# A mixture of 64 experts: the combine weights of expert pairs 4 to 31 brought to the partitions by DMA instead of a matmul

## The chip, the cores and the metric

One core of one Trainium2 chip runs the whole kernel as one program. The metric is the time of one execution on the device in microseconds (us); lower is better. All data are float32; matmuls that need full precision are done as three products of rounded halves ("hi" and "lo").

## The reference: what is computed

A two-layer decoder on 512 tokens (2 x 256) of width 128: local attention, cross attention, a mixture of 64 experts, causal attention, masked cross attention, a mixture of 8 experts, each followed by a layer norm. The change touches the 64 experts alone:

```python
shared = silu(x @ sg_w.T) * (x @ su_w.T) @ sd_w.T
scores = sigmoid(x @ gate_w.T) + gate_bias          # T x 64
# best 4 of 8 groups, then best 6 experts, weights normalised
comb   = zeros((T, E)).at[arange(T)[:, None], topk_i].add(topk_w)
h      = silu(einsum('th,eih->eti', x, eg_w)) * einsum('th,eih->eti', x, eu_w)
routed = einsum('eti,ehi,te->th', h, ed_w, comb)
```

An expert has 64 hidden units, so two experts (a pair) fill the 128 partitions: 32 pairs, all computed for all tokens, and `comb` sets the weight of each (most are zero).

## The kernel before, in words

The engines' programs are written out by hand; every order between engines is a semaphore. Stage 2 (the 64 experts) treats the shared expert as pair -1 and then pairs 0 to 31. A pair p uses slot p % 4 of the weight buffers (`raw`, `whi`, `wlo`) and parity p % 2 of the PSUM banks (gate in bank par, up in bank 2 + par, combine weights and then h in bank 4 + par, the running sum of all pairs in bank 6).

What one pair costs each engine:

- SP (the DMA queue): `load_pair` (L791) loads 128 x 512 floats, 256 KB: gate, up and down weights in columns 0 to 383, and in columns 384 to 511 a 0/1 matrix that picks the pair's two experts. It waits until `pair_lo` of pair p - 4 has freed the slot.
- ACT: `pair_h_hi` (L840) rounds h of pair p; `pair_hi` (L845) rounds the raw weights of pair p + 3 as soon as the down product of pair p - 1 has freed the slot (the wait on `s_d`); `pair_silu` (L850) for pair p + 2.
- POOL: `pair_lo` (L815), what the rounding lost, for pair p + 3. For pairs 3 to 10 a step that packs keys of a later stage stands between each two of them (`k4_pool`, L487 and L491, in turn), then one long step on the values (`v4_pool`, L511), and only then pair 11.
- PE: `pair_down` of pair p (3 matmuls of 512 columns, L258 to L260), `pair_spread` of pair p + 2 (1 matmul, L950: the 0/1 matrix times the transposed combine weights `combT`, which leaves each token's weight on each of the 64 partitions of its expert), `pair_gate_up` of pair p + 3 (6 matmuls). `pair_gate_up` waits for `pair_lo` of its pair.
- DVE: `pair_h_lo` of pair p (L904), `pair_h` of pair p + 1 (L895: bank 4 + par times h, in place), `pair_h1` of pair p + 2 (L890: silu(gate) times up, into the SBUF tile `h1`).

PE, ACT and DVE run pairs 0 to 27 in a loop of four pairs a turn and the last four written out. Ahead of the loop: the top-k on DVE ends in `comb` (semaphore `s_c2`); DVE splits it into `combhl` (`s_comb`); PE transposes that (L984), does the down product of the shared expert, and waits for ACT's copy `combT` (L869); then `pair_spread(0)`, seven matmuls of `hold_clock` on an unused bank, `pair_spread(1)`. Behind the loop ACT copies the sum (L884) and the layer norm follows. SP's next loads are the head weights of stage 3 (L1063), and POOL splits five of these (`stage3_early_pool`) before its own step of the norm.

Lines to follow: L790 to L801 (SP), L813 to L832 (POOL), L834 to L885 (ACT), L887 to L939 (DVE), L941 to L1010 (PE). Lines L258 to L260 are the three matmuls of the helper `three`, used by gate, up and down alike.

Of the kernel before, what the change touches and what calls it, by code (L numbers as in the profile page):

```python
# [28 lines left out]
T = NB * S  # L29
# [34 lines left out]
    return sum(n for _, n in pack)  # L64


def build(nc, packs, rows, bproj, maskin, pairs_w, heads_w, up_w, down_w, out):
    with ExitStack() as ctx:
        early = ExitStack()
        early_last = ExitStack()  # L70
# [6 lines left out]
        def sb(name, shape, dt=F32, stack=ctx):  # L77
            return stack.enter_context(nc.sbuf_tensor(name, shape, dt))
# [763 lines left out]
        def pair_hi(act, slot, turn):  # L842

            act.wait_ge(s_gu[slot], turn * 16 + 16)
            act.activation(whi[:, slot, :], raw[:, slot, :], ACT.Copy).then_inc(s_whi, 1)  # L845

        def pair_silu(act, p, par):
            act.wait_ge(s_pg, p + 2)
            act.wait_ge(s_h1, p)
            act.activation(sg[:, par, :], psum[:, par, :], ACT.Silu).then_inc(s_silu, 1)  # L850

        def stage2_early_scalar(act):
            for p in range(-1, 3):
                pair_hi(act, p % 4, 0)

        def stage2_scalar(act):
            act.wait_ge(s_lg, 1)
            act.activation(score[:], psum[:, 5, 0:TT * E0].rearrange("p (t e) -> p t e", t=TT), ACT.Tanh,
                           scale=0.5).then_inc(s_th, 1)
            act.wait_ge(s_pg, 1)  # L860
            act.activation(sg[:, 1, :], psum[:, 1, :], ACT.Silu).then_inc(s_silu, 1)
            pair_h_hi(act, -1, 1)
            pair_silu(act, 0, 0)
            v4_scalar(act)
            for n in range(4, 8):
                k4_scalar(act, n, (4, 6)[n % 2])
            pair_silu(act, 1, 1)
            act.wait_ge(s_cT, 1)
            act.activation(combT[:], psum[:, 4, :], ACT.Copy).then_inc(s_combT, 1)  # L869
            with act.Fori(0, LOOPS) as it:  # L870
                for j in range(4):
                    pair_h_hi(act, it * 4 + j, j % 2)
                    act.wait_ge(s_d, it * 4 + j + 1)
                    pair_hi(act, (j + 3) % 4, it + 1)
                    pair_silu(act, it * 4 + j + 2, j % 2)
            for p in range(NP - 4, NP):
                pair_h_hi(act, p, p % 2)
# [80 lines left out]
        def stage2_tensor(pe):  # L958
# [28 lines left out]
            pe.wait_ge(s_combT, 1)  # L987
            pair_spread(pe, 0, 0, 0)
            hold_clock(pe, 5, 7)
            pair_spread(pe, 1, 1, 1)  # L990

            with pe.Fori(0, LOOPS) as it:
                for j in range(4):
                    pair_down(pe, it * 4 + j, j, j % 2)
                    pair_spread(pe, it * 4 + j + 2, (j + 2) % 4, j % 2)
                    pair_gate_up(pe, it * 4 + j + 3, (j + 3) % 4, (j + 1) % 2)
            for p in range(NP - 4, NP):
                pair_down(pe, p, p % 4, p % 2, last=p == NP - 1)
                if p + 2 < NP:
                    pair_spread(pe, p + 2, (p + 2) % 4, p % 2)  # L1000
# [953 lines left out]
```

## Time and profile before

| | us |
|---|---|
| median of 3 runs (lowest, highest) | 372.66 (371.87, 374.47) |
| the profiled execution | 370.17 |
| its span, first to last instruction | 368.1 |
| around the span | 2.1 |
| PE busy in the span | 340.5 (92%) |
| DVE, ACT, POOL busy | 222.0, 195.7, 131.7 |
| granted TensorE clock, mean over the span | 0.993 of full speed |

Times in the rows are microseconds from the start of the span. PE is TensorE's matmuls, PEld its weight loads (beside the matmuls), DVE VectorE, ACT ScalarE, POOL GpSimd, SP the engine that issues the DMAs. A matmul's row lasts longer than the distance to the next one, because matmuls are pipelined: the distance between two starts is what one costs. The same holds in a smaller measure for DVE and ACT.

### The profile page before, as it was taken

How to read it: one execution, taken by the hardware profiler on the slowest of the kernel's cores; microseconds unless marked ns; L12 is line 12 of the kernel's file. 1: busy time of each engine (PE TensorE's matmuls, PEld its weight loads, DVE VectorE, ACT ScalarE, POOL GpSimd, SP SyncE). 2: the span in 40 equal slices, each digit the busy share in tenths (PEclk: the TensorE clock that was granted, in tenths of full speed). 3: DMA queues.
4: the chain of work that ended last, by engine and by line, in shares of the span. 5: the costliest groups of instructions: out<-in, count | busy, mean ns of one | idle time of the engine just before them, and what ended most of it. 6: DMA issues, size and time to landing. Idle time of an engine off the chain costs nothing.

```text
span 368.1 us, 6280 instructions
## 1 busy us (share of the span) xinstructions
PE 340.5 (92%) x2109; PEld 248.9 (68%) x2109; DVE 222.0 (60%) x474; ACT 195.7 (53%) x435; POOL 131.7 (36%) x155
## 2 busy tenths in 40 slices
PE   5688999999899999899999999999888999999994
PEld 4445857578688887676777777654344467898993
DVE  1838656788688888434876666588887316212125
ACT  2167546667577776253654451447676734634430
POOL 1022444079744446630356543270000006253401
PEclk9999999999999999899999999999999999999999
DMA  7800300024333453000000000300000001112201
GB/s 201 338 0 3 92 22 3 0 63 115 108 101 103 120 145 133 1 0 0 2 3 0 2 1 2 109 8 0 3 2 0 2 2 30 60 57 85 87 28 30
DMA packets 10087, 18.92 MB, mean 51 GB/s; under 512 B 1096, under 2 KB 3024, under 8 KB 9936
## 3 DMA queue, kind: packets, MB, share of 16 engines
q1 hardware_dynamic: 10064, 18.61, 16.6%
q8 instruction: 14, 0.23, 0.3%
q14 instruction: 9, 0.07, 0.1%
HBM read 18.35 MB, written 0.26 MB: 51 GB/s over the span
## 4 chain that ended last, share of the span: by engine, by line
PE 76%; DVE 13%; ACT 4%; issue 4%; POOL 2%; DMA 1%; POOLq 0%; ACTq 0%; DVEq 0%
PE psum L258 9%; PE psum L260 9%; PE psum L259 9%; PE psum L1682 7%; DVE max L1548 5%; PE psum L1429 4%; PE psum L192 3%; PE psum L1182 3%; PE psum L1138 3%; PE psum L1169 3%; PE psum L1377 3%; PE psum L950 2%; PE psum L1156 1%; PE psum L1133 1%; PE psum L253 1%
## 5 line engine op out<-in xcount | busy, mean ns | idle before, releaser
L815 POOL TENSOR_TENSOR pair_lo<-pair_raw,pair_hi 128x384 fp32r<-128x384 f32 x33 | 33.3, 1016 | 53.3 <-ACT pair_hi L845 53.1
L1524 ACT ACTIVATE exp<-psum 128x512 f32<-128x512 f32 x64 | 34.7, 595 | 14.3 <-PE psum L1377 9.4
L258 PE MATMUL psum<-xh,pair_hi 128*128 128x512 f32 x98 | 40.1, 409 | 1.7 <-POOL pair_lo L815 1.6
L260 PE MATMUL psum<-xl,pair_hi 128*128 128x512 f32 x98 | 39.0, 398 | 0.0
L259 PE MATMUL psum<-xh,pair_lo 128*128 128x512 f32 x98 | 38.7, 395 | 0.0
L1548 DVE TENSOR_REDUCE max<-psum 128x2 f32<-128x1024 f32 x32 | 37.3, 1218 | 2.0 <-PE psum L1360 2.0
L216 POOL TENSOR_TENSOR rstd<-vare,minus_half 128x4 f32<-128x4 f32 x5 | 5.1, 1019 | 76.9 <-DVE vare L203 67.3
L1726 ACT ACTIVATE expert_hidden<-psum,expert_up_bias 128x512 f32<-128x512 f32 x32 | 21.2, 692 | 18.6 <-PE psum L260 18.4
L890 DVE TENSOR_TENSOR h_unweighted<-psum,silu_gate 128x512 f32<-128x512 f32 x32 | 22.1, 691 | 14.2 <-ACT silu_gate L850 7.3
L1075 POOL TENSOR_TENSOR probs<-probs,prob_sums_inverse 128x512 f32<-128x512 f32 x16 | 16.7, 1041 | 38.9 <-DVE prob_sums_inverse L1259 38.9
L1750 DVE SCALAR_TENSOR_TENSOR experts_summed<-psum,comb,experts_summed 128x128 f32<-128x128 f32 x28 | 7.9, 344 | 37.2 <-PE psum L1682 37.2
L192 PE MATMUL psum<-k_packed,identr 128*128 128x512 f32 x101 | 29.9, 426 | 0.0
L1216 ACT ACTIVATE probs<-psum,minus_max 128x256 f32<-128x256 f32 x32 | 14.9, 472 | 23.7 <-DVE minus_max L1253 23.7
L1682 PEld LDWEIGHTS psum<-expert_down_raw,expert_hidden 128*128 128x128 f32 x224 | 26.1, 192 | 0.6
L1682 PE MATMUL psum<-expert_down_raw,expert_hidden 128*128 128x128 f32 x224 | 26.1, 275 | 0.0
L850 ACT ACTIVATE silu_gate<-psum 128x512 f32<-128x512 f32 x32 | 19.2, 599 | 12.3 <-PE psum L260 12.3
L845 ACT ACTIVATE pair_hi<-pair_raw 128x512 fp32r<-128x512 f32 x33 | 20.5, 632 | 7.7 <-PE psum L260 7.7
L904 DVE TENSOR_TENSOR h_lo<-psum,h_hi 128x512 fp32r<-128x512 f32 x33 | 22.5, 682 | 1.4 <-ACT h_hi L840 1.3
L1377 PEld LDWEIGHTS psum<-q_packed_with_max,k_packed 32*128 32x128 f32 x124 | 12.8, 182 | 15.6 <-issue 8.8
L258 PEld LDWEIGHTS psum<-xh,pair_hi 128*128 128x128 f32 x98 | 18.4, 188 | 7.1 <-issue 2.7
L895 DVE TENSOR_TENSOR psum<-psum,h_unweighted 128x512 f32<-128x512 f32 x32 | 22.1, 690 | 1.9 <-PE psum L950 1.9
L192 PEld LDWEIGHTS psum<-k_packed,identr 128*128 128x128 f32 x101 | 18.7, 199 | 5.9 <-issue 2.7
(313 smaller groups left out, 808.6 us busy)
## 6 DMA issues: line engine op xcount, KB each, us to landing
pair_raw<-pairs_w SPq DMA_DIRECT2D x33, 256.0 KB, 2.6
expert_up_raw<-up_w SPq DMA_DIRECT2D x8, 258.0 KB, 2.7
expert_down_raw<-down_w SPq DMA_DIRECT2D x8, 256.0 KB, 2.6
head_w_raw<-heads_w SPq DMA_DIRECT2D x8, 192.0 KB, 4.2
pk_cross<-pack_cross SPq DMA_DIRECT2D x1, 1026.5 KB, 8.8
pk_masked<-pack_masked SPq DMA_DIRECT2D x1, 646.5 KB, 10.0
pk_heads<-pack_heads SPq DMA_DIRECT2D x1, 577.0 KB, 9.6
pk_front<-pack_front SPq DMA_DIRECT2D x1, 448.0 KB, 3.2
```

Of the source, the lines that this page charges most:

```text
L192: pe.matmul(psum[:, bank, :], identr[:], KX[:, 0, 0:512], start=True, stop=True)
L258: pe.matmul(out_, wh, ah, start=start, stop=False, skip_group_check=skip)
L259: pe.matmul(out_, wl, ah, start=False, stop=False, skip_group_check=skip)
L260: return pe.matmul(out_, wh, al, start=False, stop=stop, skip_group_check=skip)
L815: pool.tensor_tensor(wlo[:, slot, :], raw[:, slot, 0:384], whi[:, slot, 0:384].bitcast(F32), ALU.subtract).then_inc(s_wlo, 1)
L890: dve.tensor_tensor(h1[:, par, :], psum[:, 2 + par, :], sg[:, par, :], ALU.mult).then_inc(s_h1, 1)
L895: dve.tensor_tensor(psum[:, 4 + par, :], psum[:, 4 + par, :], h1[:, par, :], ALU.mult).then_inc(s_h, 1)
L904: dve.tensor_tensor(hlo[:, par, :], psum[:, 4 + par, :], hhi[:, par, :].bitcast(F32), ALU.subtract).then_inc(s_hlo, 1)
L1377: ins = pe.matmul(psum[:, KBANK[(n - n % 4 + j) % 3], a * S:a * S + S], KX[r, t, k:k + 128], Qx[r, t, b * S:b * S + S], start=True, stop=True)
L1524: act.activation(P4[:, n % PS4, :], psum[:, KBANK[n % 3], :], ACT.Exp, scale=SCALE4).then_inc(s_xe, 1)
L1548: dve.tensor_reduce(rows[:, 2 * pair:2 * pair + 2, ROW_MAX], psum[:, 2 * (m % 2):2 * (m % 2) + 2, :], AX, ALU.max).then_inc(s_xm, 1)
L1682: ins = pe.matmul(psum[:, 4 + par, i * 128:i * 128 + 128], hT[:, par, c, i * 128:i * 128 + 128], dnr[:, par, c * D:c * D + D], start=c == ...
```

## The change

The transposed combine weights are made a second time as a plain float32 tile of 64 experts x 512 tokens (`c32`: four more transposes on PE into bank 5, and an ACT copy ahead of that of `combT`). SP stores it to a DRAM scratch tensor, waits for the store, and from pair 4 on loads for each pair the two rows of its experts, each repeated over 64 partitions (`load_spread`: two DMAs, 128 x 2 KB in all, into one of four slots of the new tile `wsp`). The matmul `pair_spread` and the rounding of the 0/1 columns are left out for pairs 4 to 31, and their weight loads shrink to 384 columns. DVE's `pair_h1_psum` now writes h into PSUM bank 4 + par, and `pair_h_weighted` multiplies it there by `wsp`. The loops lose one turn of four pairs, which is written out ahead of them. SP's order in the loop: weights of pair p + 5, wait for h of pair p, combine weights of pair p + 4. The core of the diff:

```diff
+        wsp = sb("weights_spread", [128, 4, T], stack=hidden)
+        c32 = sb("combine_T_f32", [E0, T], stack=hidden)
...
+        s_wsp = [sem(f"weights_spread_{i}") for i in range(4)]
+        s_wt = sem("weights_T_stored")
+        LOOPS = (NP - 8) // 4
...
+        def load_pair_weights(sp, p, slot):
+
+            sp.dma_start(raw[:, slot, 0:384], pairs_w[p + 1, :, 0:384]).then_inc(s_gu[slot], 16)
+
+        def load_spread(sp, p, slot):
+            for a in range(2):
+                sp.dma_start(wsp[a * I0:a * I0 + I0, slot, :],
+                             weights_t[2 * p + a, :, :].broadcast_to([I0, T])).then_inc(s_wsp[slot], 16)
+
         def stage2_sync(sp):
             for p in range(-1, 3):
                 load_pair(sp, p, p % 4)
-            with sp.Fori(0, LOOPS) as it:
+            sp.wait_ge(s_wlo, 1)
+            load_pair(sp, 3, 3)
+            for p in range(4, 7):
+                sp.wait_ge(s_wlo, p - 2)
+                load_pair_weights(sp, p, p % 4)
+            sp.wait_ge(s_combT, 1)
+            sp.dma_start(weights_t.rearrange("e o t -> e (o t)"), c32[:]).then_inc(s_wt, 16)
+            sp.wait_ge(s_wt, 16)
+            for p in range(4, 8):
+                load_spread(sp, p, p % 4)
+            for p in range(7, 9):
+                sp.wait_ge(s_wlo, p - 2)
+                load_pair_weights(sp, p, p % 4)
+            with sp.Fori(0, LOOPS - 1) as it:
                 for j in range(4):
-                    sp.wait_ge(s_wlo, it * 4 + j + 1)
-                    load_pair(sp, it * 4 + j + 3, (j + 3) % 4)
-            sp.wait_ge(s_wlo, NP - 3)
-            load_pair(sp, NP - 1, (NP - 1) % 4)
+                    sp.wait_ge(s_wlo, it * 4 + j + 7)
+                    load_pair_weights(sp, it * 4 + j + 9, (j + 1) % 4)
+                    sp.wait_ge(s_h, it * 4 + j + 5)
+                    load_spread(sp, it * 4 + j + 8, j)
...
         def pair_hi(act, slot, turn):
 
             act.wait_ge(s_gu[slot], turn * 16 + 16)
+            act.activation(whi[:, slot, 0:384], raw[:, slot, 0:384], ACT.Copy).then_inc(s_whi, 1)
...
             act.wait_ge(s_cT, 1)
+            act.activation(c32[:], psum[0:E0, 5, :], ACT.Copy).then_inc(s_combT, 1)
+            act.wait_ge(s_cT, 2)
             act.activation(combT[:], psum[:, 4, :], ACT.Copy).then_inc(s_combT, 1)
...
+        def pair_h1_psum(dve, p, par):
+
+            dve.wait_ge(s_silu, p + 2)
+            dve.wait_ge(s_pu, p + 2)
+            dve.wait_ge(s_hlo, p)
+            dve.tensor_tensor(psum[:, 4 + par, :], psum[:, 2 + par, :], sg[:, par, :], ALU.mult).then_inc(s_h1, 1)
+
+        def pair_h_weighted(dve, p, par, slot, turn):
+            dve.wait_ge(s_wsp[slot], turn * 32 + 32)
+            dve.wait_ge(s_h1, p + 2)
+            dve.tensor_tensor(psum[:, 4 + par, :], psum[:, 4 + par, :], wsp[:, slot, :], ALU.mult).then_inc(s_h, 1)
...
             with dve.Fori(0, LOOPS) as it:
                 for j in range(4):
-                    pair_h_lo(dve, it * 4 + j, j % 2)
-                    pair_h(dve, it * 4 + j + 1, (j + 1) % 2)
-                    pair_h1(dve, it * 4 + j + 2, j % 2)
+                    pair_h_lo(dve, it * 4 + j + 4, j % 2)
+                    pair_h_weighted(dve, it * 4 + j + 5, (j + 1) % 2, (j + 1) % 4, it + (j + 1) // 4)
+                    pair_h1_psum(dve, it * 4 + j + 6, j % 2)
...
             pe.wait_ge(s_k4a, 8)
+            pe.wait_ge(s_c2, 1)
+            for i in range(TT):
+                ins = pe.transpose(psum[0:E0, 5, i * 128:i * 128 + 128], comb[:, i, :], ident)
+            ins.then_inc(s_cT, 1)
             pe.wait_ge(s_comb, 1)
...
+            for p in range(4):
+                pair_down(pe, p, p, p % 2)
+                if p < 2:
+                    pair_spread(pe, p + 2, p + 2, p % 2)
+                pair_gate_up(pe, p + 3, (p + 3) % 4, (p + 1) % 2)
             with pe.Fori(0, LOOPS) as it:
                 for j in range(4):
-                    pair_down(pe, it * 4 + j, j, j % 2)
-                    pair_spread(pe, it * 4 + j + 2, (j + 2) % 4, j % 2)
-                    pair_gate_up(pe, it * 4 + j + 3, (j + 3) % 4, (j + 1) % 2)
+                    pair_down(pe, it * 4 + j + 4, j, j % 2)
+                    pair_gate_up(pe, it * 4 + j + 7, (j + 3) % 4, (j + 1) % 2)
```

## Rows read from the trace of the kernel before

**Rows 1.** Busy time by stretch; the last three: PE clock, DMA share, GB/s.
```profile
97.50:146.50 49.00, 48.97 (x210) 39.40 (x210) 38.56 (x62) 34.87 (x61) 22.96 (x24) 1.00 0.43 124
```

**Rows 2.** PE in order of time: start, us, engine, line, operation [idle before].
```profile
97.53 0.50 PE L258 MATMUL psum<-xh,pair_hi 128*128 128x512 f32 x1 [1.65 <-POOL pair_lo L815]
...
101.38 0.39 PE L258 MATMUL psum<-h_hi,pair_hi 128*128 128x512 f32 x1
...
102.07 0.39 PE L950 MATMUL psum<-comb_T,pair_hi 128*128 128x512 f32 x1
...
103.70 0.39 PE L258 MATMUL psum<-h_hi,pair_hi 128*128 128x512 f32 x1
```

**Rows 3.** Groups of PE by line, 97.5 to 146.5 us: busy, mean ns.
```profile
L950 PE MATMUL psum<-comb_T,pair_hi 128*128 128x512 f32 x21 | 8.2, 393 | 0.0
```

**Rows 4.** DVE in order of time, columns as in rows 2.
```profile
75.90 0.69 DVE L895 TENSOR_TENSOR psum<-psum,h_unweighted 128x512 f32<-128x512 f32 x1
...
77.86 0.69 DVE L895 TENSOR_TENSOR psum<-psum,h_unweighted 128x512 f32<-128x512 f32 x1
...
101.65 0.69 DVE L890 TENSOR_TENSOR h_unweighted<-psum,silu_gate 128x512 f32<-128x512 f32 x1 [0.43 <-PE psum L260]
```

**Rows 5.** ACT in order of time.
```profile
102.27 0.63 ACT L845 ACTIVATE pair_hi<-pair_raw 128x512 fp32r<-128x512 f32 x1 [0.30 <-PE psum L260]
```

**Rows 6.** POOL in order of time.
```profile
75.85 1.02 POOL L815 TENSOR_TENSOR pair_lo<-pair_raw,pair_hi 128x384 fp32r<-128x384 f32 x1 [16.01 <-ACT pair_hi L845]
...
82.50 1.02 POOL L815 TENSOR_TENSOR pair_lo<-pair_raw,pair_hi 128x384 fp32r<-128x384 f32 x1 [0.30 <-ACT pair_hi L845]
...
87.16 1.02 POOL L815 TENSOR_TENSOR pair_lo<-pair_raw,pair_hi 128x384 fp32r<-128x384 f32 x1 [0.28 <-ACT pair_hi L845]
...
91.81 1.02 POOL L815 TENSOR_TENSOR pair_lo<-pair_raw,pair_hi 128x384 fp32r<-128x384 f32 x1 [0.37 <-ACT pair_hi L845]
...
94.05 2.40 POOL L511 TENSOR_TENSOR v_packed<-P,rowb 128x1024 f32<-128x1024 f32 x1
96.39 1.98 POOL L815 TENSOR_TENSOR pair_lo<-pair_raw,pair_hi 128x384 fp32r<-128x384 f32 x2
...
102.98 1.02 POOL L815 TENSOR_TENSOR pair_lo<-pair_raw,pair_hi 128x384 fp32r<-128x384 f32 x1 [1.31 <-ACT pair_hi L845]
```

**Rows 7.** Waits from 76 to 146 us: total us, times, longest.
```profile
PE psum L258 <- POOL pair_lo L815: 1.6, 1, 1.6
```

**Rows 8.** All engines in order of time, ahead of the loop.
```profile
72.11 0.60 PE L984 MATMUL psum<-pk_ident,comb_hi_lo 128*128 128x128 f32 x4
...
72.74 0.60 ACT L869 ACTIVATE comb_T<-psum 128x512 fp32r<-128x512 f32 x1 [1.94 <-PE psum L984]
...
73.39 0.50 PE L950 MATMUL psum<-comb_T,pair_hi 128*128 128x512 f32 x1
```

**Rows 9.** All engines in order of time, the end of the experts.
```profile
146.27 0.40 PE L950 MATMUL psum<-comb_T,pair_hi 128*128 128x512 f32 x1
...
147.06 0.69 DVE L895 TENSOR_TENSOR psum<-psum,h_unweighted 128x512 f32<-128x512 f32 x1
```

**Rows 10.** Busy time by stretch, as rows 1.
```profile
5.00:8.00 3.00, 3.00 (x15) 2.91 (x14) 1.19 (x2) 0.81 (x2) 0.00 (x0) 1.00 0.99 182
136.00:137.00 1.00, 1.00 (x6) 0.78 (x5) 0.57 (x2) 0.94 (x2) 0.57 (x1) 1.00 0.94 341
```

**Rows 11.** DMA issues: count, KB each, us to landing.
```profile
pair_raw<-pairs_w SPq DMA_DIRECT2D x33, 256.0 KB, 2.6
...
rowb<-rows SPq DMA_DIRECT2D x1, 352.0 KB, 6.2
out<-x_tok SPq DMA_DIRECT2D x2, 128.0 KB, 1.8
...
maskb<-mask_in SPq DMA_DIRECT2D x1, 128.0 KB, 7.2
```

**Rows 12.** SP's DMA issues in order of time.
```profile
134.87 3.66 SPq L1063 DMA_DIRECT2D head_w_raw<-heads_w  x8
```

More of the change, by code:

```diff
@@ L64, in width, with build @@
     return sum(n for _, n in pack)
-def build(nc, packs, rows, bproj, maskin, pairs_w, heads_w, up_w, down_w, out):
+def build(nc, packs, rows, bproj, maskin, pairs_w, heads_w, up_w, down_w, weights_t, out):
     with ExitStack() as ctx:
@@ L752, in build @@
         s_combT = sem("combine_weights_T_copied")
-        LOOPS = (NP - 4) // 4
+        s_wsp = [sem(f"weights_spread_{i}") for i in range(4)]
+        s_wt = sem("weights_T_stored")
+        LOOPS = (NP - 8) // 4
         def bc(ap, n):
@@ L795, in stage2_sync @@
                 load_pair(sp, p, p % 4)
-            with sp.Fori(0, LOOPS) as it:
-                for j in range(4):
-                    sp.wait_ge(s_wlo, it * 4 + j + 1)
-                    load_pair(sp, it * 4 + j + 3, (j + 3) % 4)
-            sp.wait_ge(s_wlo, NP - 3)
-            load_pair(sp, NP - 1, (NP - 1) % 4)
+            sp.wait_ge(s_wlo, 1)
[12 more added lines that the diff above has]
+            with sp.Fori(0, LOOPS - 1) as it:
+                for j in range(4):
+                    sp.wait_ge(s_wlo, it * 4 + j + 7)
+                    load_pair_weights(sp, it * 4 + j + 9, (j + 1) % 4)
+                    sp.wait_ge(s_h, it * 4 + j + 5)
+                    load_spread(sp, it * 4 + j + 8, j)
+            for p in range(NP - 8, NP - 4):
+                if p + 5 < NP:
+                    sp.wait_ge(s_wlo, p + 3)
+                    load_pair_weights(sp, p + 5, (p + 5) % 4)
+                sp.wait_ge(s_h, p + 1)
+                load_spread(sp, p + 4, p % 4)
         def constants_pool(pool):
@@ L825, in stage2_pool @@
             v4_pool(pool)
-            with pool.Fori(0, LOOPS - 3) as it:
+            with pool.Fori(0, LOOPS - 2) as it:
                 for j in range(4):
                     pair_lo(pool, it * 4 + j + 11, (j + 3) % 4)
-            for p in range(4 * LOOPS - 1, NP):
+            for p in range(NP - 5, NP):
                 pair_lo(pool, p, p % 4)
@@ L844, in pair_hi, with pair_hi_spread @@
             act.wait_ge(s_gu[slot], turn * 16 + 16)
+            act.activation(whi[:, slot, 0:384], raw[:, slot, 0:384], ACT.Copy).then_inc(s_whi, 1)
+        def pair_hi_spread(act, slot, turn):
+            act.wait_ge(s_gu[slot], turn * 16 + 16)
             act.activation(whi[:, slot, :], raw[:, slot, :], ACT.Copy).then_inc(s_whi, 1)
@@ L853, in stage2_early_scalar @@
             for p in range(-1, 3):
-                pair_hi(act, p % 4, 0)
+                pair_hi_spread(act, p % 4, 0)
         def stage2_scalar(act):
@@ L868, in stage2_scalar @@
             act.wait_ge(s_cT, 1)
+            act.activation(c32[:], psum[0:E0, 5, :], ACT.Copy).then_inc(s_combT, 1)
+            act.wait_ge(s_cT, 2)
             act.activation(combT[:], psum[:, 4, :], ACT.Copy).then_inc(s_combT, 1)
+            for p in range(4):
+                pair_h_hi(act, p, p % 2)
+                act.wait_ge(s_d, p + 1)
+                if p == 0:
+                    pair_hi_spread(act, 3, 1)
+                else:
+                    pair_hi(act, (p + 3) % 4, 1)
+                pair_silu(act, p + 2, p % 2)
             with act.Fori(0, LOOPS) as it:
                 for j in range(4):
[L872 to L875, printed above, removed]
+                    pair_h_hi(act, it * 4 + j + 4, j % 2)
+                    act.wait_ge(s_d, it * 4 + j + 5)
+                    pair_hi(act, (j + 3) % 4, it + 2)
+                    pair_silu(act, it * 4 + j + 6, j % 2)
             for p in range(NP - 4, NP):
+                act.wait_ge(s_d, p)
                 pair_h_hi(act, p, p % 2)
@@ L926, in stage2_vector @@
             pair_h(dve, 0, 0)
+            for p in range(2):
+                pair_h_lo(dve, p, p % 2)
+                pair_h(dve, p + 1, (p + 1) % 2)
+                pair_h1(dve, p + 2, p % 2)
+            pair_h_lo(dve, 2, 0)
+            pair_h(dve, 3, 1)
+            pair_h1_psum(dve, 4, 0)
+            pair_h_lo(dve, 3, 1)
+            pair_h_weighted(dve, 4, 0, 0, 0)
+            pair_h1_psum(dve, 5, 1)
             with dve.Fori(0, LOOPS) as it:
                 for j in range(4):
-                    pair_h_lo(dve, it * 4 + j, j % 2)
-                    pair_h(dve, it * 4 + j + 1, (j + 1) % 2)
-                    pair_h1(dve, it * 4 + j + 2, j % 2)
+                    pair_h_lo(dve, it * 4 + j + 4, j % 2)
+                    pair_h_weighted(dve, it * 4 + j + 5, (j + 1) % 2, (j + 1) % 4, it + (j + 1) // 4)
+                    pair_h1_psum(dve, it * 4 + j + 6, j % 2)
             for p in range(NP - 4, NP):
@@ L934, in stage2_vector @@
                 if p + 1 < NP:
-                    pair_h(dve, p + 1, (p + 1) % 2)
+                    pair_h_weighted(dve, p + 1, (p + 1) % 2, (p + 1) % 4, (p - 3) // 4)
                 if p + 2 < NP:
-                    pair_h1(dve, p + 2, p % 2)
+                    pair_h1_psum(dve, p + 2, p % 2)
             norm_vector(dve, 2)
@@ L986, in stage2_tensor @@
             pair_down(pe, -1, 3, 1, first=True)
-            pe.wait_ge(s_combT, 1)
+            pe.wait_ge(s_combT, 2)
             pair_spread(pe, 0, 0, 0)
@@ L990, in stage2_tensor @@
             pair_spread(pe, 1, 1, 1)
+            for p in range(4):
+                pair_down(pe, p, p, p % 2)
+                if p < 2:
+                    pair_spread(pe, p + 2, p + 2, p % 2)
+                pair_gate_up(pe, p + 3, (p + 3) % 4, (p + 1) % 2)
             with pe.Fori(0, LOOPS) as it:
                 for j in range(4):
-                    pair_down(pe, it * 4 + j, j, j % 2)
-                    pair_spread(pe, it * 4 + j + 2, (j + 2) % 4, j % 2)
-                    pair_gate_up(pe, it * 4 + j + 3, (j + 3) % 4, (j + 1) % 2)
+                    pair_down(pe, it * 4 + j + 4, j, j % 2)
+                    pair_gate_up(pe, it * 4 + j + 7, (j + 3) % 4, (j + 1) % 2)
             for p in range(NP - 4, NP):
                 pair_down(pe, p, p % 4, p % 2, last=p == NP - 1)
-                if p + 2 < NP:
-                    pair_spread(pe, p + 2, (p + 2) % 4, p % 2)
                 if p + 3 < NP:
@@ L1948 @@
     out = nc.dram_tensor("out", (T, D), F32, kind="ExternalOutput").ap()
+    weights_t = nc.dram_tensor("combine_weights_t", (E0, 1, T), F32, kind="Internal").ap()
     build(nc, {n: aps["pack_" + n] for n in PACKS}, aps["rows"], aps["bproj"], aps["mask_in"],
-          aps["pairs_w"], aps["heads_w"], aps["up_w"], aps["down_w"],
+          aps["pairs_w"], aps["heads_w"], aps["up_w"], aps["down_w"], weights_t,
           out.rearrange("(t p) d -> p t d", p=128))
```

## Prediction

> **What bounds the kernel now.** I read the busy time by stretch first. From 97.5 to 146.5 us, which is pairs 11 to the end, PE is busy 48.97 of 49.00 us at full granted clock (1.00, the 2.4 GHz level), while DVE, ACT and POOL stand at 38.6, 34.9 and 23.0 and the DMA engines at 0.43 [rows 1]. Then PE in order of time: the down product of a pair starts at 101.38, the spread at 102.07, the next pair's down product at 103.70. So a pair costs 2.32 us for 10 matmuls, 0.232 us each, without a gap [rows 2]. The spread is one of the ten; 21 of them lie behind the gap at 97.53 [rows 3]. Third, the waits from 76 to 146 us: PE waits for POOL once, 1.6 us [rows 7]; it is the gap before 97.53 [rows 2]. In POOL's order of time one sees why: the weights of pair 11 stand behind the key steps and a long step of 2.40 us, and its `pair_lo` starts at 96.39 only [rows 6]. So two regimes: PE is the bound, but up to pair 11 POOL is nearly one too.
>
> **Spreads removed.** Pairs 4 to 31 lose theirs, 28. The first 7 (pairs 4 to 10) lie before the gap, 20 (11 to 30) between the gap and the last gate/up product. The 28th gives nothing: in the tail DVE, not PE, sets the pace (the spread starts at 146.27 and takes 0.40, DVE takes its result up at 147.06, when its own queue lets it) [rows 9]. Behind the gap: 20 x 0.232 = 4.64 us, if the new period of 9 x 0.232 = 2.09 us is held.
>
> **What is late next behind the gap.** DVE's own ring, from one `pair_h` through rounding to the next, is 77.86 - 75.90 = 1.96 us where it ran unhindered, and in the loop DVE idles 0.43 us a pair for PE [rows 4]; it still does three operations of the same shapes, and `pair_h1_psum` waits for an `h_lo` that DVE itself issued two operations before. I take nothing for it; bounds 0 and 0.1 us a pair. The weight ring is closer: down ends issuing at 102.07, `pair_hi` starts at 102.27 and takes 0.63 [rows 5], `pair_lo` starts at 102.98 and takes 1.02, until 104.00 [rows 6], and PE picks a finished `pair_lo` up 0.12 later (96.39 + 1.02 = 97.41 against 97.53) [rows 2, 6]: 104.12. At the new period gate/up of that pair is due at 102.07 + 2.09 = 104.16. The margin is 0.04 us, more if a `pair_hi` of 384 instead of 512 columns is quicker, which no row shows: between 0 and a quarter of 0.63, 0.16. I take 0.1 and hence no wait.
>
> **Before the gap.** PE would be 7 x 0.232 = 1.62 us earlier there, but POOL cannot be. From `pair_lo` of pair 3 to that of pair 11 is 96.39 - 75.85 = 20.54 us, with idle time of 0.30, 0.28 and 0.37 for ACT in it [rows 6]. The 0.30 at pair 6 stays by some 0.2, since two of the three periods before it keep their spread; the others go. So 0.74 us can be won, and the start is later: four transposes more on PE (those of `combhl` take 0.60 for four [rows 8]) and the copy of `c32` ahead of that of `combT` on ACT, which waits for nothing else (0.60 [rows 8]). Bounds of the delay of `pair_spread(0)`, at 73.39 [rows 8]: 0, if all stays under the shared expert's down product, and 1.2, both in a row. I take 0.5: the first copy starts at 72.74 when the second would have, and successive ACT starts overlap a little. DVE, ACT and POOL all queue behind that spread, so the 0.5 moves pair 3 on POOL too. Net at pair 11: 0.74 - 0.5 = 0.2 us.
>
> **Sum.** 4.64 + 0.2 = 4.8 us. The profiled execution took 370.17 (span 368.1 and 2.1 around it) and becomes 365.3; the median of the runs shown is 2.5 higher, 372.66, and becomes 367.8.
>
> **Transfers added.** The sum holds if they are hidden. Per pair 196,608 B of weights (384 columns) and 262,144 B of combine weights, against 262,144 B before. Ordinary loads in a backlog ran at 341 GB/s from 136 to 137 us [rows 10]: 0.58 us for the weights. For one row read many times the nearest rows are `rowb` and `maskb`: from 5 to 8 us, when these were moving, the DMA engines were busy 0.99 of the time and moved 182 GB/s [rows 10], and the two landed 6.2 and 7.2 us after issue, against 2.6 for a pair's load [rows 11]. That gives 1.44 us for the combine weights, 2.02 for the pair, just under 2.09. From below, all at 341: 1.35. From above: no row shows a load onto 64 partitions; if each half gets half the rate, 91 GB/s, 2.88 + 0.58 = 3.46 us. I take 2.02, by the row of the nearest kind.
>
> The Trainium skill bears on this in a sentence that the sum does without: "SBUF — State Buffer", section "Door 1: The DMA port swizzle (why `[64,N]` ≈ `[32,N]`)", says that 64 partitions reach 8 of the 16 ports, 196 GB/s against 328 at 1 MiB. By its figure alone an estimate is 1.34 us for the combine weights and a time of 367.8 as well; on top of the slow repeated row it is the second rival below. No run here shows a load to 64 partitions.
>
> A slow transfer does not cost at once. The combine weights of pair p + 4 are issued when h of pair p is done, four periods (8.4 us) ahead; landing takes 2.6 [rows 11] and the issues about 0.46 each (3.66 for 8 [rows 12]), so some 5 us of backlog can build up. With d us of transfers a pair over 28 pairs the wait is 28 x (d - 2.09) - 5 us: nothing up to d = 2.27, the whole gain gone at d = 2.44. SP's queue itself is no bound: 3 x 0.46 = 1.4 us a pair.
>
> At the start `c32` is ready at about 73.3, its store lands about 0.46 + 1.8 later [rows 11, 12], at 75.6, and pair 4's combine weights 3.1 after that, 78.7; they are wanted two periods after 77.86 [rows 4], past 82. The weights of pair 7 stand behind eight issues (3.7 us) and 1 MB of combine weights (5.8 us at 182 GB/s), so they land at about 84, close to when POOL comes to pair 7 (82.50 + 2.35). I take no wait; it may be 1 us. At the end SP's loads for stage 3 stand behind the last combine weights, which wait for h of pair 27: some 147.06 - 4 x 2.32 - 4.0 = 133.8 [rows 9], so they go at about 135.4 instead of 134.87 [rows 12] and land 3 to 7 us before the experts end. That stays hidden.
>
> **Rivals.**
> 1. *Part of the transfers show.* At 135 to 150 GB/s for the combine weights d is 2.33 to 2.52, the wait 2 to 7 us, the time 369.5 to 375. For: the margin between 2.02 and 2.09 is thin. Against: 5 us of lead. DVE would wait in `pair_h_weighted`, late in the loop.
> 2. *The transfers become the bound (slower).* The repeated row is slow, and each half of the partitions is slow by itself; at 120 GB/s, between 91 and 182, d = 2.18 + 0.58 = 2.76 and the wait 28 x 0.67 - 5 = 13.8 us: 381.6, and 401 at 3.46. From d = 2.58 (3.7 us over before) it is slower by over 1%. For: the engines were full at 182 GB/s in the only stretch of this kind. Against: half of that stretch's packets are `maskb`'s rows of 1 KB, half as long as the new ones.
> 3. *PE does not reach 2.09.* If the weight ring or DVE's third wait costs 0.15 us a pair, 20 pairs take 3 us back: 370.8. For: the margin of 0.04 to 0.2. Against: `pair_hi` gets shorter, and DVE has 0.43 to spare now.
>
> **How the numbers follow.** Forecast 0.55 (own range 366.5 to 369.5, for the 0 to 1.2 of the start and 1 us at pair 7), rival 1 0.13, rival 2 0.20, rival 3 0.12. One per cent, 3.7 us, is about what runs can tell; faster by more means under 368.9. Of the forecast 0.47 lies there, of rival 3 0.02: 0.49. Within 1%: 0.08 of the forecast, 0.13, 0.10 of rival 3: 0.31. Slower: 0.20. The range goes from 366 to 378: beyond it lie most of rival 2 and a little of gain if the 0.5 at the start is hidden, together under 0.2.
>
> **What would show it.** Right: matmul starts of 2.09 us a pair behind pair 11, PE still busy without gaps; a gap of about 2.8 us or more before pair 11's gate/up, since PE comes earlier and POOL does not; `pair_spread(0)` near 73.9; DVE with idle time for PE of 0.2 us a pair. Wrong: DVE waiting for `weights_spread` loads, DMA share near 1 from 85 to 140 us and landings growing towards 8 us (rivals 1, 2); PE waiting 0.1 to 0.2 us a pair for `pair_lo` (rival 3).

## The result, and the profile after

| | before | after |
|---|---|---|
| median of 4 executions (lowest, highest) | 372.26 (369.87, 374.47) | 368.02 (364.08, 369.3) |
| the profiled execution | 370.17 | 367.88 |
| its span | 368.1 | 366.0 |
| granted TensorE clock, mean over the span | 0.993 | 0.989 |

The ratio is 0.9892 [0.9845, 0.9939]: 4.2 us, 1.1%, faster, against 4.8 us and 367.8 forecast. The median came out as forecast. The profiled execution did not: 367.88 against 365.3. So the stage itself must be measured. POOL's step of the norm (L216) stands at both ends of it:

POOL in order of time, kernel before: start, us, engine, line, operation [idle before].
```profile
53.42 1.02 POOL L216 TENSOR_TENSOR rstd<-vare,minus_half 128x4 f32<-128x4 f32 x1 [0.23 <-DVE vare L203]
...
153.92 1.02 POOL L216 TENSOR_TENSOR rstd<-vare,minus_half 128x4 f32<-128x4 f32 x1 [2.70 <-DVE vare L203]
```
The same of the kernel after:
```profile
54.16 1.02 POOL L216 TENSOR_TENSOR rstd<-vare,minus_half 128x4 f32<-128x4 f32 x1 [0.23 <-DVE vare L203]
...
151.21 1.02 POOL L216 TENSOR_TENSOR rstd<-vare,minus_half 128x4 f32<-128x4 f32 x1 [2.09 <-DVE vare L203]
```
From norm to norm it is 100.50 before and 97.05 after: 3.45 us less. The changed kernel entered it 0.74 later, which is no doing of the change: in a kernel without it (b4 below) that norm stands at 54.01. Behind the second norm it took 0.6 us more, with a stretch at half clock at 272.86, and around the span 0.2 less: 3.45 - 0.74 - 0.6 + 0.2 = 2.3 us, what the profiled executions differ by.

*The start of the stage* answers to [rows 8], all engines in order of time:
```profile
70.95 0.43 DVE L792 TENSOR_TENSOR comb<-comb,weight_sum 128x256 f32<-128x256 f32 x1
...
72.88 0.60 PE L1053 MATMUL psum<-pk_ident,comb 128*64 128x128 f32 x4
...
73.32 0.60 PE L1057 MATMUL psum<-pk_ident,comb_hi_lo 128*128 128x128 f32 x4
...
73.52 0.59 ACT L905 ACTIVATE combine_T_f<-psum 64x512 f32<-64x512 f32 x1 [1.95 <-PE psum L1053]
...
74.01 0.58 ACT L907 ACTIVATE comb_T<-psum 128x512 fp32r<-128x512 f32 x1
...
74.64 0.50 PE L1019 MATMUL psum<-comb_T,pair_hi 128*128 128x512 f32 x1
```
The two copies start 0.49 apart, and the first spread starts 3.69 behind the last step of `comb` (74.64 - 70.95). Before, the last step of `comb` started at 70.20 and the spread at 73.39 [rows 8]: 3.19.
```profile
70.20 0.43 DVE L788 TENSOR_TENSOR comb<-comb,weight_sum 128x256 f32<-128x256 f32 x1
```
The delay is 0.50, as taken. The spread at 74.64 is the "near 73.9" of the forecast and the 0.74 by which the stage began later.

*POOL up to pair 11*, answering to [rows 6]:
```profile
77.10 1.01 POOL L847 TENSOR_TENSOR pair_lo<-pair_raw,pair_hi 128x384 fp32r<-128x384 f32 x1 [16.51 <-ACT pair_hi L881]
...
83.64 1.02 POOL L847 TENSOR_TENSOR pair_lo<-pair_raw,pair_hi 128x384 fp32r<-128x384 f32 x1 [0.20 <-ACT pair_hi L877]
...
94.52 2.37 POOL L511 TENSOR_TENSOR v_packed<-P,rowb 128x1024 f32<-128x1024 f32 x1
96.85 1.96 POOL L847 TENSOR_TENSOR pair_lo<-pair_raw,pair_hi 128x384 fp32r<-128x384 f32 x2
```
Pair 3 to pair 11 is 19.75 us instead of 20.54: only the 0.20 at pair 6 is left of the three idle times.

*The gap and what follows it*, answering to [rows 2], PE alone:
```profile
97.97 0.50 PE L258 MATMUL psum<-xh,pair_hi 128*128 128x512 f32 x1 [2.25 <-POOL pair_lo L847]
...
98.77 0.60 PE L258 MATMUL psum<-xh,pair_hi 128*128 128x512 f32 x1
99.17 0.63 PE L259 MATMUL psum<-xh,pair_lo 128*128 128x512 f32 x1
99.59 0.63 PE L260 MATMUL psum<-xl,pair_hi 128*128 128x512 f32 x1
100.02 0.63 PE L258 MATMUL psum<-h_hi,pair_hi 128*128 128x512 f32 x1
...
103.10 0.39 PE L258 MATMUL psum<-h_hi,pair_hi 128*128 128x512 f32 x1
...
105.20 0.40 PE L258 MATMUL psum<-h_hi,pair_hi 128*128 128x512 f32 x1
```
Busy time by stretch (columns as in [rows 1]):
```profile
97.00:104.00 7.00, 6.03 (x19) 4.81 (x20) 2.55 (x6) 2.71 (x6) 2.82 (x3) 0.76 0.48 135
104.00:140.00 36.00, 36.00 (x155) 28.58 (x154) 32.38 (x53) 28.56 (x52) 17.30 (x17) 1.00 0.65 208
```
The wait for pair 11 grew from 1.65 to 2.25. Then something that no row of before shows here: soon after the wait the matmuls stand 0.43 apart instead of 0.23, for 3.4 us from 98.78 (granted clock 0.5, the 1.2 GHz level; 0.76 on average from 97 to 104). From 103.10 on the loop runs: 19 periods to the down product at 143.15, 2.108 each, against 20 periods of 2.327 before, PE without a gap.

*Transfers*, answering to [rows 11] (count, KB each, us to landing):
```profile
weights_spread<-combine_weights_t SPq DMA_DIRECT2D x56, 128.0 KB, 3.0
pair_raw<-pairs_w SPq DMA_DIRECT2D x28, 192.0 KB, 2.9
```
The engines were busy 0.65 of the loop and moved 208 GB/s. DVE waits for PE and ACT alone, 0.20 us a pair, so no transfer shows:
```profile
130.77 0.70 DVE L949 TENSOR_TENSOR psum<-psum,silu_gate 128x512 f32<-128x512 f32 x1 [0.20 <-PE psum L260]
```

### The profile page after: what moved, and what is told of

Same layout as the page of the kernel before. It is cut to its first block, busy times and chain, and to the rows that moved or that the text cites. A ratio compares the mean times of both kernels' runs of the same rounds, so it can differ in the third digit from the quotient of the medians.

```text
span 366.0 us, 6339 instructions
## 1 busy us (share of the span) xinstructions
PE 337.5 (92%) x2085; PEld 244.1 (67%) x2085; DVE 222.0 (61%) x474; ACT 194.6 (53%) x436; POOL 131.4 (36%) x155
## 4 chain that ended last, share of the span: by engine, by line
PE 70%; DVE 13%; POOL 6%; issue 5%; ACT 4%; DMA 2%; POOLq 0%; SPq 0%; ACTq 0%; DVEq 0%
PE psum L258 8%; PE psum L260 8%; PE psum L259 8%; PE psum L1757 5%; PE psum L1504 4%; DVE max L1623 4%; PE psum L1257 3%; PE psum L1452 3%; PE psum L1213 3%; PE psum L1244 3%; PE psum L192 2%; PE psum L1231 1%; POOL pair_lo L847 1%; PE psum L1208 1%; PE psum L253 1%
## 5 line engine op out<-in xcount | busy, mean ns | idle before, releaser
L216 POOL TENSOR_TENSOR rstd<-vare,minus_half 128x4 f32<-128x4 f32 x5 | 5.1, 1018 | 77.4 <-DVE vare L203 67.6
L192 PE MATMUL psum<-k_packed,identr 128*128 128x512 f32 x101 | 28.6, 410 | 0.0
L949 DVE TENSOR_TENSOR psum<-psum,silu_gate 128x512 f32<-128x512 f32 x28 | 19.6, 700 | 10.3 <-PE psum L260 7.8
L1452 PE MATMUL psum<-q_packed_with_max,k_packed 32*128 32x256 f32 x124 | 21.1, 354 | 2.1 <-ACT exp L1599 2.0
L872 ACT ACTIVATE h_hi<-psum 128x512 fp32r<-128x512 f32 x33 | 19.7, 597 | 4.8 <-DVE psum L942 1.7
L260 PEld LDWEIGHTS psum<-xl,pair_hi 128*128 128x128 f32 x98 | 18.7, 191 | 4.5
```

Source lines behind the costliest of these rows:

```text
L192: pe.matmul(psum[:, bank, :], identr[:], KX[:, 0, 0:512], start=True, stop=True)
L260: return pe.matmul(out_, wh, al, start=False, stop=stop, skip_group_check=skip)
L1452: ins = pe.matmul(psum[:, KBANK[(n - n % 4 + j) % 3], a * S:a * S + S], KX[r, t, k:k + 128], Qx[r, t, b * S:b * S + S], start=True, stop=True)
```

## Experiments

Two theories on the gain that is lacking behind the gap: A, the half-clock stretch behind the longer wait takes 1.5 us; B, the new loop is slower than nine matmuls, by DVE, the weight ring or the transfers. "Stage" is the time from norm to norm in the profiled execution.

| run | what it changes | stage, us | at half clock in the stage (us) | median, us (n) | ratio to before |
|---|---|---|---|---|---|
| before | | 100.50 | 151.5, at the norm (3.4) | | |
| after | | 97.05 | 98.8 (3.4) | 368.02 (4) | 0.9892 [0.9845, 0.9939] |
| a1 | after again | 97.08 | 98.6 (3.4) | 368.27 (6) | 0.9902 [0.9872, 0.9932] |
| a2 | the wait filled | 97.05 | 144.1 (6.8) | 368.14 (10) | 0.9899 [0.9859, 0.9939] |
| a3 | POOL's long step cut | 93.38 | none | 363.75 (4) | 0.9798 [0.9752, 0.9844] |
| a4 | `c32` off the start's path | 96.31 | none | 367.0 (4) | 0.9865 [0.9815, 0.9916] |
| b1 | 48 of the 56 loads left out | 97.38 | 97.2, 148.4 (3.4 each) | 368.63 (8) | 0.9902 [0.9861, 0.9943] |
| b2 | 256 KB more a pair | 107.87 | 97.3 (3.4), 155.3 (6.8) | 378.37 (2) | 1.019 [1.0115, 1.0266] |
| b3 | 512 KB more a pair | 124.76 | 172.2 (6.8) | 392.0 (2) | none |
| b4 | before, long step cut | 98.67 | 150.1 | 370.01 (10) | 0.9954 [0.9915, 0.9992] |
| c1 | a3 again | 93.85 | 144.4 (3.4) | 364.21 (6) | 0.9824 [0.9773, 0.9875] |
| c2 | a3 with a4's start mended | 93.83 | 143.6 (3.4) | 363.5 (6) | 0.98 [0.9746, 0.9854] |
| c3 | before, its wait longer | 101.64 | 151.0 | 372.43 (8) | 1.0018 [0.9977, 1.006] |

The two executions of b3, 394.93 and 389.07 us, lie too far apart for a ratio, so b3 is read from the trace of the longer one.

**a1: after again.** No edit.

> The changed kernel again, to stand beside the others on one chip. Theory A (clock): in its profile PE waits 2.25 us for the weights of pair 11, and right behind that wait the granted clock is 0.5 for 3.4 us; that costs about 1.5 us of the 4.64 expected. Then executions with that stretch take about 368 us and one without it about 366 or less. Theory B (no link): the half-clock stretch is an accident of that one profile and the missing 1.5 us lie in the loop (waits for transfers, for pair_lo, DVE). Then the loop's period is above 2.12 us in every profile.

The 2.25 us wait, the stretch (98.63, 3.4 us) and the period came again. B falls for the loop; A's correlation stands, with its cause untested.

**a2: the wait filled.** Nine matmuls where PE waits for pair 11, on a PSUM bank that is overwritten next (two turns of PE's loop are written out for it).

```diff
+                if p == 8:
+                    pe.wait_ge(s_h1, p + 3)
+                    hold_clock(pe, (p + 1) % 2, 9)
                 pair_gate_up(pe, p + 3, (p + 3) % 4, (p + 1) % 2)
```


> PE's wait ahead of pair 11's gate/up is filled with 9 matmuls of 512 columns on a bank that is about to be overwritten (PE's loop has its first two turns written out for that). The wait itself stays. Theory A: no stretch at half clock between 97 and 104 us, and 1.0 to 1.5 us less than the changed kernel: about 366.5. Theory B: the same time as the changed kernel within 0.5 us.

PE in order of time, and busy time by stretch:
```profile
94.54 2.25 PE L192 MATMUL psum<-k_packed,identr 128*128 128x512 f32 x9
96.91 0.50 PE L258 MATMUL psum<-xh,pair_hi 128*128 128x512 f32 x1
```
```profile
97.00:104.00 7.00, 7.00 (x31) 5.65 (x31) 4.94 (x8) 4.95 (x9) 2.86 (x3) 1.00 0.51 158
...
142.00:156.00 14.00, 11.95 (x42) 8.62 (x42) 5.40 (x19) 4.52 (x9) 9.69 (x13) 0.76 0.02 8
```
No half clock at 97 to 104, and yet the stage is as long as after's: 6.8 us at half clock stood at 144 to 151 instead, in the last down products and the norm. From pair 11 to the copy of the sum on ACT a2 took 48.94 us, and the norm 4.36 behind the copy; in a4 below, which has no half clock, these are 48.31 and 3.43. So what was won behind the wait was paid at the end, and the 1.5 us less was missed. One profile can't say whether filling the wait moved the stretch or only met another one.

**a3: POOL's long step in two halves** (2.37 us became 1.28 and 1.29), the second behind pair 12's weights. It takes away what makes PE wait.

```diff
-            v4_pool(pool)
-            with pool.Fori(0, LOOPS - 2) as it:
+            for a in range(2):
+                pair_lo(pool, 11 + a, (11 + a) % 4)
+                v4_pool(pool, a)
+            for p in range(13, 15):
+                pair_lo(pool, p, p % 4)
+            with pool.Fori(0, LOOPS - 3) as it:
```


> POOL's long step on the values (2.4 us) is cut in two halves, behind pair_lo of pairs 11 and 12 instead of ahead of pair 11. PE's wait for pair 11 should fall from 2.25 us to 0.3 us or less, with waits of up to 0.3 us at pairs 12 and 13. Theory A: that wait (about 1.7 us net) and the half-clock stretch (1.5 us) both go: about 365.0. Theory B: only the wait goes: about 366.3.

PE's down products of successive pairs:
```profile
94.79 0.39 PE L258 MATMUL psum<-h_hi,pair_hi 128*128 128x512 f32 x1
...
97.06 0.40 PE L258 MATMUL psum<-h_hi,pair_hi 128*128 128x512 f32 x1
...
99.29 0.40 PE L258 MATMUL psum<-h_hi,pair_hi 128*128 128x512 f32 x1
```
Periods of 2.27, 2.23 and 2.16, then 2.1: 0.36 us in all is left of the wait. The stage lost 3.7 us more and the kernel stands 2% below before, the first that beats both. A wait costs more than its idle time: in a4 below, where it is 2.25 and no half clock follows, the period with the wait is 4.61, 2.51 above 2.10. So 2.51 - 0.36 = 2.15 of the 3.7 is the wait, and the stretch's 1.5 is the rest.

**a4: the `c32` transposes and copy behind those that the first spread needs** on PE and ACT, with one `hold_clock` matmul fewer, to win the 0.5 us of the start back.

```diff
-            pe.wait_ge(s_c2, 1)
-            for i in range(TT):
-                ins = pe.transpose(psum[0:E0, 5, i * 128:i * 128 + 128], comb[:, i, :], ident)
-            ins.then_inc(s_cT, 1)
...
+            pe.wait_ge(s_c2, 1)
+            for i in range(TT):
+                ins = pe.transpose(psum[0:E0, 5, i * 128:i * 128 + 128], comb[:, i, :], ident)
+            ins.then_inc(s_cT, 1)
+            pe.wait_ge(s_combT, 1)
```


> The extra transposes and the copy of the float32 combine weights come behind the shared expert's down product and behind the copy of combT; one clock-holding matmul less. The first spread should start 3.2 us after the last step of comb, as before the change, instead of 3.7: 0.5 us less than the changed kernel, by either theory, unless POOL's wait or the clock takes it back (Theory A: the wait for pair 11 stays 2.2 us and the half-clock stretch may still come).

ACT, then PE, in order of time:
```profile
86.03 0.53 ACT L877 ACTIVATE pair_hi<-pair_raw 128x384 fp32r<-128x384 f32 x1 [1.48 <-DMA pair_raw<-pairs_w]
```
```profile
87.76 0.49 PE L258 MATMUL psum<-xh,pair_hi 128*128 128x512 f32 x1 [0.89 <-POOL pair_lo L847]
...
98.72 0.49 PE L258 MATMUL psum<-xh,pair_hi 128*128 128x512 f32 x1 [2.25 <-POOL pair_lo L847]
...
100.22 0.39 PE L258 MATMUL psum<-h_hi,pair_hi 128*128 128x512 f32 x1
...
102.33 0.40 PE L258 MATMUL psum<-h_hi,pair_hi 128*128 128x512 f32 x1
```
The first spread came 3.39 instead of 3.69 behind `comb`. But the store of `c32` and with it SP's queue moved back, and pair 7's own weights, behind eight loads, came 1.48 us too late: the edge that the prediction put at "close", "it may be 1 us". By pair 11 all of the start's gain was gone and more (44.57 us behind the norm, after 43.81).

It also has the pair that was wanted: the same 2.25 us wait, with no half clock behind it.

| | gate/up of pair 11 | copy of the sum on ACT | between | norm, behind the copy |
|---|---|---|---|---|
| before | 97.53 | 150.16 | 52.63 | 3.76 |
| after | 97.97 | 147.78 | 49.81 | 3.43 |
| a4 | 98.72 | 147.03 | 48.31 | 3.43 |

The copies of before, after and a4, in this order:
```profile
150.16 0.60 ACT L884 ACTIVATE xT_f<-psum 128x512 f32<-128x512 f32 x1 [1.78 <-PE psum L260]
```
```profile
147.78 0.60 ACT L931 ACTIVATE xT_f<-psum 128x512 f32<-128x512 f32 x1 [1.79 <-PE psum L260]
```
```profile
147.03 0.60 ACT L931 ACTIVATE xT_f<-psum 128x512 f32<-128x512 f32 x1 [1.79 <-PE psum L260]
```
After and a4 do the same work here and differ by 1.50 us, with 3.4 us at half clock in the one (a1 and b1, which have it too, took 49.86 and 49.74). That is the stretch's price; eight matmuls 0.2 longer each are 1.6.

**b1: most loads left out.** Pairs 8 to 31 take the combine weights of pairs 4 to 7, 48 of 56 loads are not made.

```diff
-                    sp.wait_ge(s_h, it * 4 + j + 5)
-                    load_spread(sp, it * 4 + j + 8, j)
...
-            dve.wait_ge(s_wsp[slot], turn * 32 + 32)
+            dve.wait_ge(s_wsp[slot], 32)
```


> The combine-weight loads of pairs 8 to 31 are left out; these pairs are multiplied by the weights of pairs 4 to 7 (48 of the 56 loads go). If the transfers are hidden in the changed kernel: the same loop period of 2.10 us and the stage as long as in the changed kernel, within 0.3 us. If they cost (rival 1 of the prediction): up to 1.5 us less.

```profile
104.00:140.00 36.00, 36.00 (x156) 28.57 (x155) 32.37 (x53) 28.48 (x52) 17.47 (x18) 1.00 0.42 125
```
The DMA share falls from 0.65 to 0.42 and the stage does not get shorter (97.38 against 97.05, with a second half-clock stretch near the norm). From pair 11 to the copy of the sum, ahead of that stretch, it is 49.74 against 49.81. The transfers were hidden altogether.

**b2 and b3: more loads.** For pairs 8 to 31 a third load of repeated rows, onto all 128 partitions of tiles that idle in this stage: 256 KB in b2 (rows of 2 KB), 512 KB in b3 (rows of 4 KB).

```diff
+        def load_more(sp, p, slot):
+            sp.dma_start(spare[slot][:, 0:512], more_t[p, :, 0:512].broadcast_to([128, 512])).then_inc(s_wsp[slot], 16)
...
+                    load_more(sp, it * 4 + j + 8, j)
...
-            dve.wait_ge(s_wsp[slot], turn * 32 + 32)
+            dve.wait_ge(s_wsp[slot], turn * 48 + 32)
```


> From pair 8 on a third load a pair: the pair's first row repeated on 128 partitions (128 x 2 KB, into a tile nobody reads then). In the profile of the changed kernel the DMA engines were busy 0.67 of 2.10 us with both halves and the weights, so d = 1.4 us and the repeated rows 0.7 us. By that: d = 2.1, the same time within 0.5 us. By the recorded price of 1.44 us: d = 3.5 and 24 x 1.37 - 5 = 28 us more.

> As one_more, but the extra load has 128 rows of 4 KB (both rows of the pair, 512 KB). By the measured share: d = 1.4 + 1.4 = 2.8 and 24 x 0.71 - 5 = 12 us more than the changed kernel, with DVE waiting for the loads of weights_spread. By the recorded price: d = 4.9 and some 60 us more. If it costs nothing, the 5 us of lead or the price is wrong the other way.

Busy time by stretch and waits (total, times, longest) of b2:
```profile
104.00:140.00 36.00, 32.13 (x128) 22.58 (x127) 26.79 (x44) 20.92 (x41) 14.16 (x14) 1.00 0.98 268
```
```profile
ACT pair_hi L886 <- DMA pair_raw<-pairs_w: 19.5, 17, 2.0
```
and of b3:
```profile
104.00:140.00 36.00, 24.39 (x93) 16.82 (x94) 20.76 (x32) 15.01 (x31) 10.11 (x11) 1.00 1.05 283
```
```profile
ACT pair_hi L886 <- DMA pair_raw<-pairs_w: 31.6, 17, 2.4
...
PE psum L258 <- POOL pair_lo L856: 15.9, 13, 2.2
...
DVE psum L963 <- DMA P1T<-combine_weights_t: 4.0, 7, 0.9
```
Now the transfers are the bound. b2 was expected unchanged and lost 10.8 us: a miss on the price of the added load. Its period from 108.81 on is 2.68 (13 pairs), that of b3 3.50 (12 pairs), which is the price of a pair's transfers under load. The prediction's wait formula, with 24 pairs of extra loads and a lead of 5 us, gives 24 x (2.68 - 2.11) - 5 = 8.7 and 24 x (3.50 - 2.11) - 5 = 28.4; measured 10.8 and 27.7 over after. From pair 11 to the copy of the sum, which leaves the norm's half clock out, it is 9.9 and, with the 1.5 us of half clock that b3 lacks behind its wait, 27.8. So the lead is worth some 4 to 5.5 us, near the 5 that was taken. What came late first was not the combine weights, issued 7.4 us and more ahead of their use in after's loop, but the pairs' own weights in the same queue, issued 5.6 us ahead.

The steps give the price of the two half loads, as an estimate: 256 KB more cost 3.50 - 2.68 = 0.82 us, the pair's weights 0.58 by [rows 10]; 2.68 - 0.82 - 0.58 leaves 1.28 us, 205 GB/s. The Trainium skill ("SBUF — State Buffer", section "Door 1: The DMA port swizzle (why `[64,N]` ≈ `[32,N]`)") gives 196 GB/s for loads to 64 partitions, measured at 1 MiB. The estimate lies close to it, but it is for 128 KB loads, and comes from rows of two lengths and one execution of b3.

**b4: before with a3's edit**, the long step in two halves behind pairs 11 and 12.

```diff
-            v4_pool(pool)
+            for a in range(2):
+                pair_lo(pool, 11 + a, (11 + a) % 4)
+                v4_pool(pool, a)
```


> The kernel before, with POOL's long step cut and put behind pairs 11 and 12 as in v4_split. Only PE's wait of 1.65 us for pair 11 can go: 1.4 to 1.65 us less than before, about 370.6. Then the spreads are worth 370.6 - 363.75 = 6.9 us where POOL does not stand in the way (28 x 0.232 - 0.5 = 6.0 was worked out). If POOL's step were not what held the change back, this kernel would gain as much as v4_split did over the changed kernel, 4.5 us.

The 1.65 us wait is gone (no row of it in the waits), the stage is 1.83 shorter. It separates the two edits: with POOL's step cut in both, the change gains 98.67 - 93.38 = 5.3 us of stage by a3, and 98.67 - 93.85 = 4.8 by c1, whose profile has half clock near the norm as b4's has; with the step whole it is 3.45. The 6.0 that had been worked out is not reached.

**c1 and c2: a3 again, and a3 with a4's order and the weights of pairs 7 and 8 moved up in SP's queue**, behind the spread loads of pairs 4 and 5. The diff of c2 is those of a3 and a4 and this:

```diff
             for p in range(4, 8):
                 load_spread(sp, p, p % 4)
-            for p in range(7, 9):
-                sp.wait_ge(s_wlo, p - 2)
-                load_pair_weights(sp, p, p % 4)
+                if p < 6:
+                    sp.wait_ge(s_wlo, p + 1)
+                    load_pair_weights(sp, p + 3, (p + 3) % 4)
```


> v4_split again, beside the kernel of the next run: 363.8 us, the stage (from the norm step ahead of it to the one behind it) 93.4 us.

> v4_split, and c32 made behind combT as in c32_late, and the weights of pairs 7 and 8 issued between the first combine-weight loads instead of behind all eight. The first spread starts 3.2 us after the last step of comb (3.7 in v4_split), and ACT doesn't wait for the weights of pair 7 (1.5 us in c32_late). Theory A: the stage is 0.5 us shorter, 92.9 us, and the time 363.3. If the reordered loads are late elsewhere, or if POOL's key steps set the pace from a start of their own, nothing is won.

c1 repeats a3 (364.21 against 363.75). c2 doesn't gain the 0.5 us: its stage is 93.83 against 93.85. The first spread comes 3.39 behind `comb` again, but that is only 0.26 less than the 3.65 of c1. PE then waits for `pair_lo` in more places (1.0 us in five weight loads, 0.6 in three in c1), and at the copy of the sum 0.19 is left (72.94 us behind `comb` against 73.13). The norm, in part at half clock in both, takes that back: 4.09 us behind the copy against 3.91. So the start was won by half only, POOL takes a little of it, and the half clock in the norm hides the rest.

**c3: before with a wait as long as after's.** One more POOL step ahead of pair 11 makes PE wait longer, in a kernel without the change.

```diff
+            pool.tensor_copy(kmin[:], kphi[:])
             v4_pool(pool)
```


> The kernel before, with one more POOL copy of 128 x 512 (about 0.6 us, into a tile that nobody reads any more) ahead of the long step, so that PE's wait for pair 11 grows from 1.65 to about 2.25 us, as in the changed kernel. Theory A: the granted clock is at half for 3.4 us right behind that wait (97 to 103 us) as in the changed kernel, and the stage grows by 0.6 + 1.3 = 1.9 us to 102.4. If the wait has nothing to do with the clock: 0.6 us, to 101.1, and no half-clock stretch there.

```profile
97.78 0.50 PE L258 MATMUL psum<-xh,pair_hi 128*128 128x512 f32 x1 [2.19 <-POOL pair_lo L815]
```
```profile
97.00:104.00 7.00, 6.22 (x27) 5.06 (x28) 3.79 (x6) 4.01 (x8) 3.44 (x4) 1.00 0.41 105
```
A wait of 2.19 us and no half clock behind it: from pair 11 to the copy of the sum it is 52.62 us, as before (52.63). So the length of the wait alone does not bring the stretch. The stage grew by 1.1 us, 0.56 up to pair 11 and 0.59 behind the copy, where both profiles have half clock.

## Why the prediction was right, and where its steps were not

- **Spreads removed behind the gap: right, a little less.** "20 x 0.232 = 4.64" wants a period of 2.09. Without half clock (a4) 20 periods took 42.18 against 46.53 before: 4.35 us, 2.11 each. DVE's ring cost nothing, nor did the weight ring behind the gap: after's weight loads wait for `pair_lo` twice, 0.4 us in all, and both lie ahead of it. Rival 3 stayed away.
- **The term that was missing: TensorE's clock.** The prediction let the gap grow and counted only the wait. After paid 1.50 us of half clock behind it. Against that, before's norm held a stretch of its own, worth 0.33 (3.76 - 3.43; in a3, which has none, it is 3.44 too, in c1, which has one, 3.91). Behind the gap that makes 4.35 - 1.50 + 0.33 = 3.2; measured 3.15.
- **Before the gap: right.** 0.74 won on POOL, 0.50 lost at the start: 0.2 forecast. From norm to pair 11 it is 44.11 before, 43.81 after: 0.3. The gap was said to reach "about 2.8 us or more" and reached 2.25. The prediction shows no sum for the 2.8; its own terms, 1.65 + 1.62 - 0.74, give 2.5. From the first spread PE came to the gap in 21.08 us instead of 22.49 (1.41 earlier, not 1.62: two small waits of weight loads for `pair_lo`, 0.4 in all), POOL to pair 11 in 22.21 instead of 23.00; 1.65 + 1.41 - 0.79 = 2.27.
- **Transfers: hidden, as forecast, the price too high.** 2.02 us a pair was taken; it is 0.65 x 2.11 = 1.4 us by the engines' busy share in the loop and about 1.28 + 0.58 = 1.9 by the loaded runs. Between these it stays open; either is under 2.11, and b1 leaves nothing of rivals 1 and 2. SP's issue of a half load takes 0.47 to 0.48 us in most of the loop and 0.60 at the first eight (0.65 once), against 0.46; a pair's weights take 0.34 to 0.59. At most that is 2 x 0.60 + 0.59 = 1.8 us a pair, still inside the period.
- **Pair 7's weights: "I take no wait" held**, by 0.6 us: they landed at 84.56 and ACT took them up at 85.16. The eight issues ahead of them took 4.99 us, not 3.7. In a4 the later store turned this into a wait of 1.48 us.
- **The sum for one execution was not met**: 2.3 us gained instead of 4.8, and the median's 4.2 is near the forecast in part by luck: executions of each kernel differ by about 5 us, and the interval, 2.3 to 5.8 us, holds 4.8 as well as the 3.45 of the stage. After's four took 364.08, 367.88, 368.17 and 369.3 at mean clocks of 0.999, 0.989, 0.983 and 0.976: the order of the times is that of the clocks.

## What to carry to other kernels

Where one engine is the bound and another nearly so, work taken off the first ahead of the second's long step turns into a longer wait; the gain comes where the second is free, and cutting its long step (a3) took as much off the stage as the change itself, 3.67 us, 1.5 of it the half clock. A copy of data that a matmul made can go through DRAM at no cost in the loop while its transfers stay under the bound's period. Once they don't, the wait is pairs times excess less the lead, and the first to be late is whatever shares their queue with the shortest lead, so look at that before giving a load more of it.

## What the runs showed that was not expected

- Stretches of TensorE at half clock, 3.4 us and in a2, b2 and b3 6.8, inside a stage in which PE is busy over 90% of the time (after: 90.62 of 97 us). Of the runs with a wait of 2.19 us or more for pair 11, they came there in after, a1, b1 and b2, and not in a4, b3 and c3; without such a wait (before, a2, a3, b4, c1, c2) never at that place, but in all of these except a3 near the norm.
- The wait is as long in a4 and b3 as in after; what differs is its place. In each trace all falls and rises of the granted clock lie on one beat: the starts of the stretches are whole multiples of the shortest stretch apart (after: 98.78 and 272.86). Carried to the wait, an instant of the beat cuts it in a4 (1.43 us before it, 0.82 behind), in b3 (1.72 and 0.53) and in c3 (0.80 and 1.39). In after and a1 none does, and the clock falls at the next one behind the wait; in b1 and b2 one comes in the wait's last 0.22 and 0.12 us, and the clock falls there. This fits all seven traces, but it was read off them afterwards: no run moves the wait against the beat, so it is argued and not shown. The Trainium skill ("TensorE: Matmul & The Clock Gate", section "What's actually happening") says that the chip's look at TensorE's activity runs freely and is not restarted by a kernel. The traces agree: counted from the start of the span, the beat stands elsewhere in each, also in two of one kernel (the clock falls at 98.78 in after and at 98.63 in a1).
- A repeated row cost less than was taken. The 182 GB/s of [rows 10] did not carry over: all transfers together went at 268 and 283 GB/s in b2 and b3. What held them to 182 there is not traced.
